# ScalarE instead of SyncE issues the loads of the first weight

**Profiler page.** One profiled execution on the slowest core, in us unless ns is written; L12 is line 12 of the kernel. 1 busy time (PEld: TensorE's weight loads), 2 busy tenths in 40 slices (PEclk: granted clock), 3 DMA queues, 4 the chain that ended last, 5 costly groups with the idle time before them and its releaser, 6 DMA issues.

```text
span 256.2 us, 4140 instructions; the slowest of 8 cores (255.2 to 256.2 us)
## 1 busy us (share of the span) xinstructions
PE 248.3 (97%) x1626; PEld 226.8 (89%) x1626; DVE 152.4 (59%) x406; ACT 81.9 (32%) x173; POOL 28.4 (11%) x38
## 2 busy tenths in 40 slices
PE   8899999999989999999999999999999999999993
PEld 7589999888989988888999999978889888899992
DVE  2548988888698794249873397987045311153344
ACT  4659313372314311135542050212047212330000
POOL 0000000000000000011442110327600000000220
PEclk9999999999999999999999999999999999999999
DMA  6999999600030000000000000000000000000112
GB/s 143 299 309 331 287 317 343 219 1 3 23 59 4 0 3 0 0 0 3 0 3 1 3 0 0 3 0 0 3 0 0 0 3 0 1 0 4 41 45 82
DMA packets 9412, 16.21 MB, mean 63 GB/s; under 512 B 944, under 2 KB 4400, under 8 KB 9392
## 3 DMA queue, kind: packets, MB, share of 16 engines
q1 hardware_dynamic: 9392, 15.94, 20.2%
HBM read 14.89 MB, written 1.05 MB: 62 GB/s over the span
## 4 chain that ended last, share of the span: by engine, by line
PE 76%; DVE 15%; ACT 3%; DMA 2%; issue 2%; SPq 0%; DVEq 0%; ACTq 0%
PE banks L456 57%; PE banks L678 6%; DVE A_lo L959 3%; PE banks L600 2%; PE banks L601 2%; PE banks L684 2%; DMA W_raw<-weights_dram 2%; DVE stats L1003 2%; PE banks L539 2%; PE banks L545 2%; DVE P_lo L949 1%; DVE xres L1035 1%; PE banks L542 1%; PE banks L654 1%; ACT W_hi L788 1%
## 5 line engine op out<-in xcount | busy, mean ns | idle before, releaser
L456 PE MATMUL banks<-A_hi,slab 128*128 128x512 f32 x128 | 39.9, 391 | 0.0
L456 PEld LDWEIGHTS banks<-A_hi,slab 128*128 128x128 f32 x128 | 24.0, 188 | 5.4 <-DVE slab L949 0.3
L456 PE MATMUL banks<-A_lo,slab 128*128 128x512 f32 x64 | 24.9, 389 | 0.0
L777 ACT ACTIVATE std<-mv,eps 128x2 f32<-128x2 f32 (+2 forms) x24 | 7.1, 296 | 52.4 <-DVE mv L1013 52.4
L456 PE MATMUL banks<-slab,A_hi 128*128 128x256 f32 x128 | 23.1, 283 | 0.0
L1410 POOL TENSOR_SCALAR stage<-stage,negm,rstd 128x512 f32<-128x512 f32 x8 | 6.2, 772 | 125.7 <-DVE rstd L1028 125.7
L1410 POOL TENSOR_SCALAR xres<-ytmp,negm,rstd 128x256 f32<-128x256 f32 x14 | 10.7, 772 | 85.0 <-DVE rstd L1028 85.0
L456 PEld LDWEIGHTS banks<-slab,A_hi 128*128 128x128 f32 x128 | 20.0, 192 | 0.0
L949 DVE TENSOR_TENSOR slab<-ytmp,slab 128x512 fp32r<-128x512 f32 x8 | 5.5, 693 | 23.2 <-ACT slab L931 23.2
L514 PE MATMUL banks<-P_lo,A_hi 128*128 128x256 f32 x64 | 18.2, 285 | 0.0
L513 PE MATMUL banks<-P_hi,A_hi 128*128 128x258 f32 x64 | 18.2, 284 | 0.0
(11 more groups left out here) (162 smaller groups left out, 664.0 us busy)
## 6 DMA issues: line engine op xcount, KB each, us to landing
A_raw<-adjT_dram SPq DMA_DIRECT2D x16, 256.0 KB, 8.3
slab_raw<-adj_dram SPq DMA_DIRECT2D x8, 512.0 KB, 16.3
W_raw<-weights_dram SPq DMA_DIRECT2D x10, 256.0 KB, 14.2
xres<-x_dram SPq DMA_DIRECT2D x1, 1024.0 KB, 14.5
xT_raw<-xT_dram SPq DMA_DIRECT2D x3, 256.0 KB, 5.4
out_dram<-xres SPq DMA_DIRECT2D x3, 256.0 KB, 2.7
rows_sb<-rows_dram SPq DMA_DIRECT2D x1, 640.0 KB, 12.7
ytmp<-diag_dram SPq DMA_DIRECT2D x1, 512.0 KB, 10.6
```

The source lines that it names most:

```text
L456: mm = nc.tensor.matmul(o, s, v, start=(start and i == 0), stop=(stop and i == len(passes) - 1), skip_group_check=True)
L777: nc.scalar.activation(std[:, i:i + len(norm[1])], v, ACT.Sqrt, bias=eps[:]).then_inc(std_ready.sem, std_ready.one(norm))
```

**Old kernel.**

| | before |
|---|---|
| time, median of 3 runs | 259.82 us |
| the profiled execution | 257.98 us |
| its span, slowest core (core 2) | 256.2 us |
| spans of cores 0, 4 and 6 | 255.8, 255.5, 255.9 us |
| busy on core 2: PE, PEld, DVE, ACT | 97%, 89%, 59%, 32% |
| chain that ended last: PE, DVE, ACT, DMA | 76%, 15%, 3%, 2% |
| read from HBM by the core | 14.89 MB |

**Reference program.**

```python
agg = jnp.einsum('bij,bjf->bif', adj, x) / jnp.maximum(deg, EPS)     # layer 0, deg = row sums of adj
cat = jnp.concatenate([x, agg], axis=2)
x = _layernorm(x + relu(jnp.einsum('bnf,of->bno', cat, W)))          # W is the first weight, 256 x 512
x = _layernorm(x + _L1_gnn_ref(x, adj, kernel, bias))                # relu(An @ x @ kernel + bias)
x = _layernorm(x + _L2_gnn_ref(x, adj, W1, b1, gamma, beta, W2, b2)) # two hypergraph convolutions
x = _layernorm(x + _L3_gnn_ref(x, adj, W1, b1, W2, b2, W3, b3))      # three graph convolutions
```

**Patch.** Both transfers of the first weight are issued by ScalarE on its own queue, as its first instructions, ahead of the table load that belongs to its first activation. SyncE's queue keeps x^T, A^T and all the rest, in the order of before. Sizes, semaphores and the compute are the same.

```diff
             sp.dma_start(xT_raw[:, 0:F], xT[0][:, 0:F]).then_inc(xt_first_in, 16)
-            load_weight(W_L0)
-            load_weight(W_L0 + 1)
             sp.dma_start(xT_raw[:, F:HALF], xT[0][:, F:HALF]).then_inc(xt_full[0], 16)
...
+            for i in (W_L0, W_L0 + 1):
+                act.dma_start(raw_weight(i), weights[i]).then_inc(w_full[i], 16)
             act.wait_ge(const_made, 2)
             nc.scalar.activation(warm[:], ones[:], ACT.Sqrt, bias=eps[:])
             act.wait_ge(xt_first_in, 16)
```

**Effect.** New time over old: 1.0026, so close to no change.

The changed kernel takes 260.73 us (median of 9 runs) where the kernel before takes 259.80 us (9 runs). The ratio is 1.0026, with a 95% interval of 1.0014 to 1.0038: about 0.7 us slower, where 0.4 us faster was forecast, and outside the range. The profiled execution took 260.05 us. One execution of 273.01 us was a disturbed one, with a lower granted clock in four cores; it is in the median but not in the ratio.

What follows compares the result with a forecast made beforehand. The prediction took the wait for the second chunk of the first weight as the bound at the start. Issue 0.45 us earlier, 0.4 us net, gave 259.82 - 0.4 = 259.4 us, range 258.0 to 260.5.

Steps and rivals of the forecast that it cites:

- its landing reaches the end nearly whole: Start of the kernel: what the second weight chunk's landing gains or loses reaches the end; 248.5 us left from its first matmul.
- Issuing the chunks 0.45 us earlier: Issue of the first weight's two chunks: ScalarE from 0.73 us instead of SyncE from 1.18 us, 0.4 us net gain.
- The later table load: ScalarE's start: table load near 1.63 us instead of 0.73, `warm` ends near 3.2 us, before the weight lands, costing nothing.
- the strongest slower way: Loads at the start: x^T and first A^T chunks, issued 0.9 us earlier, delay the second chunk; about 260.4 us, no own chance.
- the likeliest sum: Second chunk's landing: 0.45 us of earlier issue and little else, 0.4 us net, thus 259.4 us.
- The low rates at the start: First transfers: two queues improve the low early rates in some cores; about 1.3 us gained if the 0.8 us pause goes too.

**Why the prediction was wrong.**

The main cause: with the weight on a second queue, the three transfers that the first matmuls need (128 KB of x^T, then two weight chunks of 256 KB) move side by side instead of one behind the other, and in about half of the cores none of them is complete when it is wanted. In the first trace, in four of eight cores, x^T was copied 2 to 3 us later than before, the first weight chunk landed at 5.9 to 6.3 us instead of 3.8 to 5.6, and the second was copied at 7.3 us instead of 6.6 (means). TensorE idles for 1.4 to 2.0 us, its granted clock falls to half (1.2 GHz), and about 3 us of its first work run at 0.43 us a pass instead of 0.23. The metric is the slowest of eight cores, so a few such cores set it. The changed kernel is 0.26% slower, 0.31% in a second measurement. With ten more warm-up matmuls, which bridge most of the idle time, the late arrivals stay, the passes take 0.23 us and the slowdown is gone (ratio 0.9998, 0.9977 to 1.0020), while the same warm-up changes nothing clear of noise in the kernel before (0.9993).

Point by point:

- **"The second weight chunk is what the kernel waits for, and its landing reaches the end nearly whole."** Right as far as it goes. In the traced executions, from the first matmul on the second chunk to the end of the core took 248.2 to 248.5 us in all eight cores before, 248.2 to 248.8 us in all eight of the changed kernel with ten more warm-up matmuls, late cores included, and 248.2 to 248.4 us in the five early cores of the changed kernel in its second measurement. In its three late cores there it took 249.5 to 249.7 us: the landing reaches the end, and the slow passes add about 1.3 us, for which the forecast had nothing.
- **"Issuing the chunks 0.45 us earlier is worth about 0.4 us."** Right in size in the four cores of the first trace where x^T was in time. There the first matmul on the second chunk started at 6.89 us in the mean, against 7.29 us in the mean of eight cores before: 0.40 us gained. These are the cores whose transfers ran ahead, so the comparison flatters the change, and the slowest core counts. In the four late cores that matmul started at 8.20 us, 0.91 us later than before: 0.7 us of it is the later second chunk, the rest slow passes ahead of it in two of the cores.
- **"The later table load is off the path."** Right. ScalarE is through with it and `warm` at 3.24 us, and the earliest copy of x^T began at 3.60 us after a wait for the transfer.
- **"With two queues the weights share the engines with x^T; the strongest slower way is that x^T and A^T delay the second chunk, 260.4 us."** The delay of the second chunk came, in half of the cores: 0.7 us net, close to the 0.55 us (1.0 less 0.45) of that way, which was given as the less likely one. The step that failed is the likeliest sum, "0.45 us of earlier issue and little else": it put the sharing at next to nothing, it gave x^T, first in its queue at 0.74 us, and the first weight chunk the landings of before, and so it saw no idle TensorE. In 11 of 24 cores in three traces of kernels with the change's queues x^T was copied at 5.4 to 6.1 us; in 24 cores of three traces with all loads on one queue it never was later than 3.7 us. With SyncE holding back all its other transfers it was still late in two of eight cores, so the weights suffice. The late x^T is not the whole of it: the first weight chunk landed behind it in the four late cores of the first trace, so that x^T in time would have let the first matmul start at most some 0.2 us earlier (an estimate from those landings). With x^T put ahead of the weights in ScalarE's queue it was in time in all eight cores, the weights were later still, and the kernel was 1.3% slower.
- **"The low rates at the start improve in others."** Right: by 4.0 us the four early cores had moved 0.56 to 0.69 MB, where the eight cores before had moved 0.29 to 0.48.
- **What the sum had no term for: the clock.** With the loads of before and only 8 warm-up matmuls, slow passes alone made a core about 1.0 us longer and the kernel 0.26% slower. In core 1 of the changed kernel the path from the first matmul on the second chunk to the start of the A product took 12.1 us (8.06 to 20.16), against 10.9 us in core 4 before (7.01 to 17.95), neither with another clock loss on the way: 1.2 us.
- **The range.** It ended at 260.5 us, and 260.73 us was measured. Its slow side was priced as a delay of one transfer alike in all cores, without slow passes.

The Trainium skill, "DMA: Bandwidth & Descriptors", section "Issuing engines are not separate DMA queues", says that transfers started by different engines run on the same 16 DMA engines and interleave, so that a second issuer saves only issue time. The traces agree on the interleaving: 4.0 us into the run a late core had moved 0.42 MB, as much as a core before, but split 0.25 and 0.17 MB over the two queues. On the saving they agree in the early cores alone, 0.4 us; over all eight cores of the first trace the second chunk was copied at 6.76 us in the mean against 6.61 before, so nothing was saved, and the kernel got 0.26% slower.

The Trainium skill, "TensorE: Matmul & The Clock Gate", section "What's actually happening", says that the slow clock is the default state and activity releases it. The traces agree: the granted clock was 0.50 behind the idle time in one late core of the changed kernel, and with ten more warm-up matmuls the passes of the late cores took 0.23 us.

What stays open: why the transfers are late in some cores and in time in others of the same execution. In the first trace the late cores had moved 0.39 to 0.50 MB by 4.0 us and the early ones 0.56 to 0.69 MB, but no run tells what makes a core start slowly. Nor is it shown which idle stretch costs the clock: with SyncE's other transfers held back, one core idled 1.1 us and then took 0.43 us a pass, another idled 1.4 us and kept 0.23.

**What to carry to other kernels.**

A second queue for loads buys the issue time and gives up the order. Before moving a transfer off the first queue, list what the first instruction of the pipeline needs, and keep it in one queue in the order of need while nothing else is in flight. Where TensorE waits for a load at the start, let the warm-up reach to the latest landing in any core: judged by the slowest of eight cores, a load that is late in three of them is late.

**What the runs showed of the hardware beside that.**

- At the start little moves for a while though the transfers are issued: core 2 of the kernel before moved nothing from about 4.2 to 5.0 us. A transfer that lacks a few packets when such a low comes can land well behind it: with SyncE's other transfers held back, one core had 137 of the 144 packets of x^T at 4.0 us and copied it only at 5.68 us.
- Moving 128 KB of x^T to the head of the weights' queue, with the rest of x^T and A^T on the other, made the second chunk 2.6 us later than before in the mean (copied at 8.96 to 9.73 us, before at 6.06 to 7.05) and cost 1.3%, five times what the change itself did.
- The clock record doesn't always show a slow clock. In core 3 of the kernel before with 8 warm-up matmuls the granted clock reads 1.00 from 7 to 12 us while the passes start 0.43 us apart; the spacing of equal matmuls is the surer sign.
